# First of ten graph propagation steps: row blocks loaded in column parts, crossing rows fetched during the step and folded ahead of the last block

## What was changed

The diff below does the following in the first step. Each row block is loaded by four DMAs of 800 columns instead of one of 3200. Five blocks instead of six are kept; the sixth buffer holds `whole` and the third kept buffer, once used, holds `extra`, so neither waits for the ring. The crossing rows of groups 0 to 95 are loaded after block 21, and their matrix rows are gathered ahead of the scatters of group 100; those of the last eight groups follow when all groups have landed. Folding and adding come ahead of the tail block, whose results VectorE evacuates after all additions. The reload of the first two kept blocks for the second step waits for the write-back only, no longer for the end of the sums. A group counts as landed three groups later instead of four, in every stage that scatters. Small set-up instructions make the indices of the last eight rows.

```diff
+LAG = 3
+EARLY = 96
+def land(pool, c, g):
+    pool.wait_ge(c.scattered[g % RING], (g // RING + 1) * (G * 16))
+    pool.sem_inc(c.landed, 1)
 def scatter_half(pool, d, c, g, half):
-    if half == 0:
-        if g >= RING:
-            pool.wait_ge(c.scattered[b], g // RING * (G * 16))
-            pool.sem_inc(c.landed, 1)
+    if half == 0 and g >= LAG:
+        land(pool, c, g - LAG)
...
-        extra, whole = ring[0][0:NG, :], ring[1][0:NG, :]
+        extra, whole = kept[2][0:NG, :], kept[KEEP - 1][0:NG, :]
+        FIRST_KEEP = KEEP - 1
+        PARTS = 4
...
-            def load_kept(k):
-                sp.dma_start(kept[k], A[k]).then_inc(kept_in[k], 16)
+            def load_parts(target, k, done):
+                for part in range(PARTS):
+                    own = slice(part * (NC // PARTS), (part + 1) * (NC // PARTS))
+                    sp.dma_start(target[:, own], A[k][:, own]).then_inc(done, 16)
+            def load_extra(a, z):
+                rows = d.A[NC * NC:TRASH].rearrange("(p r) -> p r", p=NG)
+                sp.dma_start(extra[a:z, :], rows[a:z, :]).then_inc(extra_in, 16)
+            def load_first(k):
+                slot, turn = (k - FIRST_KEEP) % SLOTS, (k - FIRST_KEEP) // SLOTS
+                if turn:
+                    sp.wait_ge(first_used[slot], turn)
+                load_parts(ring[slot], k, first_in[slot])
...
-            for k in range(TN):
+            for k in range(TAIL):
                 sp.wait_ge(c.landed, sp.value_load(c.need[0:1, k:k + 1], min_val=1, max_val=NG))
-                if k < KEEP:
-                    load_kept(k)
-                elif k < TAIL:
-                    load_ring(0, k)
+                if k < FIRST_KEEP:
+                    load_parts(kept[k], k, kept_in[k])
                 else:
-                    load_tail()
+                    load_first(k)
+                if k == TAIL - 3:
+                    sp.wait_ge(c.landed, EARLY)
+                    sp.wait_ge(one_used, 1)
+                    load_extra(0, EARLY)
             sp.wait_ge(c.landed, NG)
-            sp.wait_ge(used[0], turns + 1)
-            sp.dma_start(extra, d.A[NC * NC:TRASH].rearrange("(p r) -> p r", p=NG)).then_inc(extra_in, 16)
+            load_extra(EARLY, NG)
+            load_tail()
             sp.wait_ge(x_stored, 16)
             sp.wait_ge(scattered, 32)
-            sp.wait_ge(block_done, len(chunks))
             for k in range(KEEP):
-                load_kept(k)
+                if k == 2:
+                    sp.wait_ge(block_done, len(chunks))
+                sp.dma_start(kept[k], A[k]).then_inc(kept_in[k], 16)
...
             for g in scatters:
+                if g == EARLY + LAG + 1:
+                    gather_whole(0, EARLY, c.halves)
                 for half in range(2):
                     scatter_half(pool, d, c, g, half)
...
-            for g in range(NG - RING, NG):
-                pool.wait_ge(c.scattered[g % RING], (g // RING + 1) * (G * 16))
-                pool.sem_inc(c.landed, 1)
-            pool.wait_ge(used[1], turns + 1)
-            for k in range(2):
-                pool.indirect_dma_start(whole[:, halves[k]], None, half_rows,
-                                        bass.IndirectOffsetOnAxis(ap=c.halves[:, k:k + 1],
-                                                                  axis=0)).then_inc(gathered, 16)
+            for g in range(NG - LAG, NG):
+                land(pool, c, g)
+            gather_whole(EARLY, NG, c.late_halves)
+            pool.wait_ge(tail_in, 48)
             pool.wait_ge(added, len(pieces))
...
             for k in range(TAIL):
                 row_block(0, k, False)
-            tail_block(0)
-            pe.wait_ge(extra_in, 16)
+            pe.wait_ge(h_ready, len(quads))
+            pe.wait_ge(extra_in, 32)
             pe.wait_ge(h_crossed, 16)
             for n, ((a, z), (b, e)) in enumerate(zip(chunks, pieces)):
...
-                nc.tensor.matmul(p_chunk[n], h_cross[:], extra[:, a:z], start=False, stop=True).then_inc(block_done, 1)
+                nc.tensor.matmul(p_chunk[n], h_cross[:], extra[:, a:z], start=False, stop=False)
+            tail_block(0)
             pe.wait_ge(added, len(pieces))
...
-            dve.wait_ge(gathered, 32)
+            dve.wait_ge(gathered, 64)
             for n, (a, z) in enumerate(pieces):
                 dve.wait_ge(folded, n + 1)
                 nc.vector.tensor_tensor(whole[:, a:z], whole[:, a:z], p_fold[0:NG, 0:z - a], ALU.add).then_inc(added, 1)
+            for n in range(len(chunks)):
                 evacuate(0, n)
```

More of the change, by code:

```diff
@@ L112, in begin @@
         cross_f = s.sb("cross_f", [NG, 1])
+        late_cross = s.sb("late_cross", [NG - EARLY, 1], I32)
+        late_f = s.sb("late_f", [NG - EARLY, 1])
         cross_row = s.sb("cross_row", [NG, NG], I32)
@@ L143, in begin @@
         block = s.block()
-        LOADS = (15 + S) * 16
+        LOADS = (16 + S) * 16
         @block.sync
@@ L159, in _ @@
             sp.dma_start(cross_row[:], bc(d.crossing, 0, NG)).then_inc(loaded, 16)
+            sp.dma_start(late_cross[:], d.crossing[EARLY:NG].rearrange("(p o) -> p o", o=1)).then_inc(loaded, 16)
             sp.dma_start(group_bases[:], d.group_bases).then_inc(loaded, 16)
@@ L312, in _ @@
                   nc.vector.tensor_copy(first_base[:], by_slot[:, 0:1]),
-                  nc.vector.tensor_copy(cross_f[:], c.crossing[:]))
+                  nc.vector.tensor_copy(cross_f[:], c.crossing[:]),
+                  nc.vector.tensor_copy(late_f[:], late_cross[:]))
             out(3)
@@ L317, in _ @@
                   nc.vector.tensor_scalar(c.halves[:, 0:1], cross_f[:], 2.0, None, ALU.mult),
-                  nc.vector.tensor_scalar(c.halves[:, 1:2], cross_f[:], 2.0, 1.0, ALU.mult, ALU.add))
+                  nc.vector.tensor_scalar(c.halves[:, 1:2], cross_f[:], 2.0, 1.0, ALU.mult, ALU.add),
+                  *[nc.vector.tensor_scalar(c.late_halves[:, k:k + 1], late_f[:], 2.0, float(k), ALU.mult, ALU.add)
+                    for k in range(2)])
             flat = [tile[:].rearrange("r i s -> r (i s)") for tile in (c.starts_at, c.ends_at, c.unlike)]
@@ L1374, in propagate @@
             s.sem(n) for n in ("x_flipped", "x01_ready", "h_ready", "evacuated", "block_done", "flipped", "tail_in"))
-        x_stored, h_crossed, extra_in, gathered, folded, added, scattered = (
-            s.sem(n) for n in ("x_stored", "h_crossed", "extra_in", "gathered", "folded", "added", "scattered"))
+        x_stored, h_crossed, extra_in, gathered, folded, added, scattered, one_used = (
+            s.sem(n) for n in ("x_stored", "h_crossed", "extra_in", "gathered", "folded", "added", "scattered",
+                               "one_used"))
+        first_in = [s.sem(f"first_in{k}") for k in range(SLOTS)]
+        first_used = [s.sem(f"first_used{k}") for k in range(SLOTS)]
         kept_in = [s.sem(f"kept_in{k}") for k in range(KEEP)]
@@ L1400, in load_tail @@
                              A[TAIL][0:HALF, spare:N]).then_inc(tail_in, 16)
+            def load_first(k):
[3 more added lines that the diff above has]
+                load_parts(ring[slot], k, first_in[slot])
             def load_ring(i, k):
                 slot, turn = (k - KEEP) % SLOTS, (k - KEEP) // SLOTS
-                sp.wait_ge(used[slot], i * turns + (turn + 1))
+                sp.wait_ge(used[slot], i * turns + (turn + 1 - turns))
                 sp.dma_start(ring[slot][:], A[k]).then_inc(landed[slot], 16)
@@ L1433, in _, with gather_whole @@
         def _(pool):
+            def gather_whole(a, z, index):
+                for k in range(2):
+                    pool.indirect_dma_start(whole[a:z, halves[k]], None, half_rows,
+                                            bass.IndirectOffsetOnAxis(ap=index[0:z - a, k:k + 1],
+                                                                      axis=0)).then_inc(gathered, 16)
             for g in scatters:
+                if g == EARLY + LAG + 1:
+                    gather_whole(0, EARLY, c.halves)
                 for half in range(2):
@@ L1470, in tail_block @@
             def tail_block(i):
-                pe.wait_ge(tail_in, 48 if isinstance(i, int) else 96)
+                first = isinstance(i, int)
+                pe.wait_ge(tail_in, 48 if first else 96)
                 pe.wait_ge(h_ready, i * len(quads) + len(quads))
@@ L1475, in tail_block @@
                     at = n // 2 * CH
-                    nc.tensor.matmul(p_chunk[n], h[own, TAIL, :], tail[own, at:at + z - a], start=False, stop=False)
+                    last = nc.tensor.matmul(p_chunk[n], h[own, TAIL, :], tail[own, at:at + z - a], start=False, stop=first)
+                    if first:
+                        last.then_inc(block_done, 1)
             def row_block(i, k, ends):
-                if k < KEEP:
-                    pe.wait_ge(kept_in[k], 16 if isinstance(i, int) else 32)
+                first = isinstance(i, int)
```

(15 more changed lines are left out.)

## The computation

```python
x = _layernorm(x + attention_layer(x, src, dst, ...))            # layer 1
# layer 2: ALPHA = 0.1, K_STEPS = 10
def _spmm(edge_index, edge_vals, h, n_nodes):
    row, col = (edge_index[0], edge_index[1])
    msgs = edge_vals[:, None] * h[col]
    return jax.ops.segment_sum(msgs, row, num_segments=n_nodes)
def body(_, h):
    return (1.0 - ALPHA) * _spmm(edge_index, edge_vals, h, N_NODES) + ALPHA * x
h = jax.lax.fori_loop(0, K_STEPS, body, x)                       # x: 3125 x 128, float32
x = _layernorm(x + h)
```

## Where the time went without the edit

| | |
|---|---|
| median of three runs | 3804.24 us (3803.2 to 3807.39) |
| the profiled execution | 3804.5 us, span 3802.6 us |
| TensorE busy | 3129.1 us (82%) |
| VectorE busy | 1988.6 us (52%) |
| GpSimd busy | 1715.0 us (45%) |
| granted TensorE clock, mean | 0.848 of full speed |
| first propagation step, first row block to first row block of the second step | 1119.13 to 1307.81 us |

### Profiler output for the unedited kernel

How to read it: one execution, slowest core, us unless ns; L and a number is a source line. 1 busy time by engine, 2 the same in 40 slices (tenths; PEclk the granted TensorE clock), 3 DMA queues, 4 the chain that set the end, 5 groups by cost and what they waited for, 6 DMA issues and landing times. The chain is left out here.

```text
span 3802.6 us, 65111 instructions
## 1 busy us (share of the span) xinstructions
PE 3129.1 (82%) x17339; PEld 2171.8 (57%) x17339; DVE 1988.6 (52%) x6084; ACT 1129.9 (30%) x3628; POOL 1715.0 (45%) x1715
## 2 busy tenths in 40 slices
PE   4577777777769699999999999976778764999997
PEld 2466666666555355555555555544555553888887
DVE  5789999999930000000000000027999975777776
ACT  2333433333310000000000000037888854333333
POOL 3457777777667100000000000026777752777774
PEclk8666666666679799999999999987877876999999
DMA  8964444434238575585566558534333322455553
GB/s 295 352 212 117 115 117 115 120 113 121 67 136 280 185 290 188 196 296 192 196 241 245 188 197 295 193 114 100 76 76 77 76 49 84 135 139 138 138 138 103
DMA packets 279319, 618.44 MB, mean 163 GB/s; under 512 B 111517, under 2 KB 196307, under 8 KB 250880
## 3 DMA queue, kind: packets, MB, share of 16 engines
q1 hardware_dynamic: 195920, 448.75, 34.4%
q0 software_dynamic: 80480, 166.61, 16.4%
q10 hardware_dynamic: 2848, 2.29, 0.2%
HBM read 557.59 MB, written 59.88 MB: 162 GB/s over the span
## 5 line engine op out<-in xcount | busy, mean ns | idle before, releaser
L1491 PE MATMUL prop_p_h<-prop_ring,all_acc 128*128 128x448 f32 (+1 forms) x2520 | 954.1, 539 | 10.5 <-DMA prop_ring<-scratch_A 10.5
L1491 PEld LDWEIGHTS prop_p_h<-prop_ring,all_acc 128*128 128x128 f32 x2520 | 476.5, 190 | 469.2 <-issue 458.0
L1540 DVE SCALAR_TENSOR_TENSOR all_acc<-prop_p_h,all_acc 128x448 f32<-128x448 f32 (+1 forms) x70 | 43.5, 622 | 1168.0 <-PE prop_p_h L1491 1163.2
L1704 PE MATMUL tp_p_sum<-tp_pick,tp_msg 128*128 128x128 f32 x4160 | 491.6, 278 | 68.8 <-DVE tp_msg L1659 68.8
L378 POOL COPY fin_w_row<-all_ident 128x128 f32<-128x128 f32 x1 | 0.3, 287 | 1213.0 <-POOLq L66 1213.0
L949 POOL DMA_INDIRECT attn_gat<-scratch_kv_rows,all_index x416 | 413.5, 994 | 256.2 <-issue 170.2
L1704 PEld LDWEIGHTS tp_p_sum<-tp_pick,tp_msg 128*128 128x128 f32 x4160 | 474.1, 193 | 86.7 <-issue 74.3
L1608 POOL DMA_INDIRECT tp_gat<-scratch_tp_rows,all_index x416 | 419.2, 1008 | 143.7 <-issue 103.3
L809 POOL DMA_INDIRECT scratch_A<-matrix_add,matrix_to x416 | 407.7, 980 | 154.8 <-issue 118.2
L949 POOL DMA_INDIRECT gat_gat<-scratch_xw_rows,all_index x416 | 406.5, 977 | 147.8 <-issue 127.2
L1570 ACT COPY all_acc<-prop_p_t 128x512 f32<-128x512 f32 (+1 forms) x70 | 37.8, 540 | 1359.3 <-PE prop_p_t L1467 1359.3
(11 more groups left out here) (251 smaller groups left out, 4931.1 us busy)
## 6 DMA issues: line engine op xcount, KB each, us to landing
prop_ring<-scratch_A SPq DMA_DIRECT2D x180, 1600.0 KB, 8.1
scratch_A<-fill_zeros SPq DMA_DIRECT2D x25, 1600.0 KB
attn_win<-scratch_q_rows SPq DMA_DIRECT2D x416, 64.0 KB
attn_key_row<-scratch_key SPq DMA_DIRECT2D x104, 256.0 KB
prop_kept<-scratch_A SPq DMA_DIRECT2D x8, 1600.0 KB, 16.9
attn_gat<-scratch_kv_rows,all_index POOLq DMA_INDIRECT x416
scratch_A<-matrix_add,matrix_to POOLq DMA_INDIRECT x416
gat_gat<-scratch_xw_rows,all_index POOLq DMA_INDIRECT x416
```

Of the source, the lines that this page charges most:

```text
L1491: last = nc.tensor.matmul(p_chunk[n], h[:, k, :], rows[:, a:z], start=k == 0, stop=ends)
L1540: nc.vector.scalar_tensor_tensor(ht[:, a:z], p_chunk[n], 1.0 - ALPHA, x01[:, a:z], ALU.mult, ALU.add).then_inc(evacuated, 1)
L1704: last = nc.tensor.matmul(p_sum[b % 2][:, t, :], msg[b % 2][:, t, k, :], pick[b][:, t, :], start=k == 0, stop=k == 4)
```

## A guess before measuring

The prediction took a serial tail from GpSimd's last scatters through gather, additions, write-back and reload as the bound. Terms: +2.6 us later scatters, -12.5 gather, about -1 reload and additions, sum -11 us: 3793 us, range 3786 to 3802.

## On the chip

Run time stayed within half a per cent, down by 0.3%.

The changed kernel takes 3792.36 us (median of 8 runs, 3788.32 to 3798.53), the kernel before 3803.72 us (8 runs): ratio 0.997, 95% interval 0.9959 to 0.9981, 11.4 us less. Its profiled execution took 3793.83 us.

What follows compares the result with a forecast made beforehand.

Steps and rivals of the forecast that it cites:

- The gather leaves the chain: Serial tail after the last scatters: taking 96 of 104 matrix rows out of the gather there saves 12.5 us.
- The last scatters come 2 to 3 us later: End of GpSimd's scatters: two added instructions of about 1.0 us plus a 0.3 us gap delay all groups, +2.6 us.
- The small late gather lands 5 us after its start: Before the first addition: gathers of eight rows land about 5 us after their start instead of 17.5, first addition near 1269.
- Additions as before, and about 1 us from the evacuations taken out of them and from the first blocks' earlier reload: Additions until write-back: 13.5 us as before; no evacuations between them and first reload blocks freed earlier give about -1 us.
- Tail block, evacuation and flips hide under write-back and reload: End of first step: this work hides under the write-back (8.6 us) and the reload (7.1 us), which stay.
- Block 23, the last full row block, ends at about 1264 (157 us), just ahead of the first addition: Last row block before the additions: ends at about 1264, 2.6 us later than 1260.8, just before the first addition near 1269.
- The early fetches fit into free transfer time: Before block 23: the early fetches, 2.5 MB, fit into free transfer time, at 0.69 DMA share and 235 GB/s.
- The way to the slower side: Four-part loads and fetches delay scatters of groups 100 to 103, or shorter lag stalls GpSimd: about 3815 us; slower, chance 0.08.

## Afterwards

### Why the prediction was right in its time, and where its sum was wrong

The forecast was 3793 us (3786 to 3802 us); 3792.36 us were measured. Unless a profile's own time is named, times are counted from the stage's first transposition of `x` on TensorE.

**Main cause.** The change gains 11.4 us (3803.72 to 3792.36 us) because two fetches of 1.2 MB, the gather of the first 96 matrix rows and the load of the first 96 crossing rows, are done while row blocks are still being multiplied and the scatters run, instead of after the last group has landed. With both fetches put back behind the last group, and all else as changed, the kernel took 3799.45 us against 3788.84 us with the change and 3801.28 us before it: ratio 0.9998 (0.9990 to 1.0007). Buffers, order, parts and lag by themselves gain nothing that can be seen; in the profile of that kernel the second step even came 2.9 us later than before the change.

**The gather leaves the chain, -12.5 us: near in size, but the step that failed, since the gather was not alone.** The prediction put nearly the whole gain, 12.5 us, on the gather of the matrix rows and did not ask when the crossing rows arrive. Before the change TensorE's first fold, the sum of crossing rows that needs them, started at 167.0 us, only 4.7 us ahead of the first addition:

```profile
1273.91 1.82 PE L1518 MATMUL prop_p_t<-prop_ring,all_same_row 104*104 104x448 f32 x2 [3.15 <-DMA prop_ring<-scratch_A]
```

So both fetches bounded the chain, and the load also slowed the gather: beside it the gather took 17.5 to 18.1 us, without it 11.1 and 12.2 us. With only the crossing rows put back the second step came at 197.4 us (ratio 0.9988, 6 to 7 us more than the change); with only the gather put back at 195.9 and 195.5 us (ratios 0.9971 and 0.9981, 0 to 4 us more); as changed at 189.7 and 190.3 us. By the stage's times either fetch alone costs 5 to 8 us of the 11, by the whole times the crossing rows cost more than the gather; the intervals, about 4 us to either side, don't tell whether the shares differ. That the total came out all the same is in part luck: the change fetches both early, and with the early gather alone, to which the sum gave the gain, the kernel took 3801.63 us against 3805.81 us before it, 4 us less.

**The last scatters come 2 to 3 us later: right.** They end at 145.6 us instead of 143.0, and without the two early gathers at 143.0 to 143.2 us.

**The small late gather lands 5 us after its start: too short, made up for by an earlier start.** The changed kernel's late gather starts at 154.4 us (1259.02) and releases the first addition at 162.3 us, 7.9 us later. The prediction implied a start at 156.9 us (1261.18 and the 2.6 us of later scatters). The start did not move, because less time passes between the landing of the last group, which lets SyncE issue its next load, and the gather's start. SyncE's loads, before and changed:

```profile
1257.91 1.35 SPq L1397 DMA_DIRECT2D prop_tail<-scratch_A  x2
```

```profile
1258.15 0.32 SPq L1417 DMA_DIRECT2D prop_kept<-scratch_A  x1
```

The landing came 2.5 us later, as forecast (151.0 and 153.5 us). The gather of all 104 rows started 3.3 us after it (1261.18), as it did in the three other profiles with such a gather; the gather of eight rows started 0.9 us after it, as in the four others of its kind. Why is not shown. From the landing to the first addition 20.7 us became 8.8, with the crossing rows early too; that is 12.0 us less, near the 12.5 us of the forecast. So the two errors cancel, and the first addition, forecast at about 162.1 us, came at 162.3 us. The second half of this gather, 51 KB by its shape, released the addition 6.7 us after its instruction began (1260.23 to 1266.91). The Trainium skill, "DMA: Bandwidth & Descriptors", section "Anatomy of one DMA — SWDGE (gpsimd) path", gives a DMA of GpSimd's about 2.0 us plus its bytes at 436 GB/s, an estimate of 2.1 us for this half. The trace doesn't agree; here the loads of the last crossing rows and of the tail block, issued from 1258.15 to 1260.53, were on their way at the same time, and the measurement decides.

**Additions as before, and about 1 us from the evacuations taken out of them and from the first blocks' earlier reload: right in size, wrong in reason.** The additions take 11.9 us instead of 13.5. With both fetches early and the old order, an evacuation after each addition, they also take 11.95 us. What differs is TensorE's clock in the folds. Windows of the additions (clock third from the right), before and changed:

```profile
1279.00:1292.00 13.00, 12.63 (x25) 4.96 (x26) 7.86 (x15) 0.00 (x0) 0.00 (x0) 0.80 0.01 1
```

```profile
1267.00:1279.00 12.00, 11.42 (x30) 4.51 (x32) 4.35 (x8) 0.00 (x0) 0.15 (x1) 1.00 0.00 0
```

Before, TensorE waited between its first two pairs of folds and the next for the gather, the granted clock was down (0.64 in the mean from 1268 to 1280 us of the profile), and those folds ran at the lower level of 1.2 GHz: a pair takes 1.82 us there and 1.00 us at 2.4 GHz. The first pair behind the first addition, before and changed:

```profile
1279.32 1.82 PE L1518 MATMUL prop_p_t<-prop_ring,all_same_row 104*104 104x448 f32 x2 [2.10 <-DVE prop_ring L1556]
```

```profile
1267.58 1.00 PE L1568 MATMUL prop_p_t<-prop_kept,all_same_row 104*104 104x448 f32 x2 [1.49 <-DVE all_den L1607]
```

In the changed kernel TensorE works on block 23 for 7.8 us right up to the folds; the clock, at 0.50 when that block begins, is back at 1.00 when they start. All four profiles with a fetch put back, in which TensorE waits again, have additions of 13.8 to 14.6 us. The prediction had no term for the clock, so that its 1 us was about met is luck. The reload takes 7.0 us against 7.1: freeing two blocks earlier brought nothing that shows.

**Tail block, evacuation and flips hide under write-back and reload: right.** With both fetches early but the tail block ahead of the folds the ratio is 0.9977 (0.9966 to 0.9988), 2 to 3 us more than the change; the intervals overlap, but the second step came at 194.7 us, against 189.7 and 190.3 us. Before the change the tail block cost nothing in that place, since TensorE waited another 3.15 us for the crossing rows behind it. So by the stage's times the order pays together with the fetches.

**Block 23, the last full row block, ends at about 1264 (157 us), just ahead of the first addition: too early.** It ended at 160.0 us, and in a second execution at 162.5 us, 1 us ahead of the first addition. Its load was issued at 142.8 us, and TensorE started on it 9.4 us later, against 7.7 us before. The early fetches are not what lengthens this: with both put back late it was 12.9 us, with the gather put back 11.7 and 11.8 us. The cause stays open.

**The early fetches fit into free transfer time: right for the end, not for block 22.** The DMA share from 1222 to 1244 us of the profile went from 0.53 to 0.93, and row block 22 waited 7.6 us for its load; with one of the two fetches put back it waited 2.0 to 2.9 us, with both not at all. That cost nothing that shows: block 22 was done at 146.8 us, and block 23, whose load has to wait for the scatters, started 5.4 us after it.

**The way to the slower side, scatters delayed by the loads or by the shorter lag, did not come.** GpSimd's scatters keep their pace (978 ns against 980 ns each, 155.3 us idle against 154.8). One load per block instead of four gives 0.9968: the parts neither help nor hurt by more than the noise. The Trainium skill, "DMA: Bandwidth & Descriptors", section "Queues, rings and completion order", says that each DMA engine goes round among its queues a packet at a time. By that, taking the packets that the profile counts for those of the page, shorter row packets, 2.8 KB on average instead of 11.4 KB, should let the scatters' packets through sooner. The last group's landing doesn't show it: it came 8.0 us after the last scatter before the change, 8.0 and 9.1 us with four parts and 9.2 us with one load in the changed kernel. The shorter lag was not tried by itself, but the traces show no delay by it: from GpSimd's first gather of the attention stage to the first transposition of `x` it takes 1039.3 us before the change and 1036.7 to 1039.5 us in the eight profiles with the shorter lag.

### What to carry to other kernels

When a profile names one transfer as what ends a wait, look for the one that landed just ahead of it: taking the first away gains only up to the second, and the two may have slowed each other. Data that is mostly complete early can be fetched early, with only the last part fetched at the end; it pays even where it makes an earlier stage wait, if that stage has slack to the end. An order of work that cost nothing in the shadow of a wait is to be looked at again when the wait is gone.

### What the runs showed of the hardware that was not expected

A wait costs twice where TensorE comes after it: the folds' chain took 11.94 us when TensorE had been working right up to it, and 13.5 to 14.6 us in the five profiles where it had been idle, with the same instructions. And 51 KB gathered at the end of the chain took 6.7 us, so a last part left for the end isn't free although it is small, at least with another load on its way.
